# Score masks written by ScalarE, three gram blocks instead of four, and a key scaling split around the residual sum

**Trace summary.** One profiled execution on the slowest core, in us unless ns is written; L12 is line 12 of the kernel. 1 busy time (PEld: TensorE's weight loads), 2 busy tenths in 40 slices (PEclk: granted clock), 3 DMA queues, 4 the chain that ended last, 5 costly groups with the idle time before them and its releaser, 6 DMA issues.

```text
span 1807.4 us, 35363 instructions
## 1 busy us (share of the span) xinstructions
PE 1732.8 (96%) x12177; PEld 1560.3 (86%) x12177; DVE 1271.2 (70%) x3001; ACT 736.9 (41%) x1542; POOL 643.7 (36%) x504
## 2 busy tenths in 40 slices
PE   7999999999999998899999999999999999999998
PEld 6888988889889878798898988898989987887887
DVE  4567777677777676667766666776666687876776
ACT  4444443434434353333343334443333444444443
POOL 0111111111111116444444454444455416655665
PEclk9999999999999998999999999999999999999999
DMA  5000101001001041111111111111111131121100
GB/s 170 1 27 27 42 26 37 27 26 41 26 26 38 19 157 36 40 43 48 48 38 46 36 45 46 33 45 38 44 46 46 33 112 50 36 71 36 35 13 24
DMA packets 102371, 80.41 MB, mean 44 GB/s; under 512 B 9617, under 2 KB 100885, under 8 KB 101781
## 3 DMA queue, kind: packets, MB, share of 16 engines
q1 hardware_dynamic: 102292, 79.41, 15.2%
HBM read 41.62 MB, written 16.78 MB: 32 GB/s over the span
## 4 chain that ended last, share of the span: by engine, by line
PE 82%; DVE 10%; issue 3%; ACT 2%; DMA 1%; POOL 1%; SPq 1%; DVEq 0%; POOLq 0%; ACTq 0%
PE b_proj L509 28%; PE b_out L509 19%; PE b_score L509 18%; PE b_pv L509 10%; PE b_pv L745 3%; PE b_misc L509 2%; DVE keys L1522 2%; DVE U L1285 1%; PE b_misc L587 1%; DVE keys L1508 1%; DVE summed L1434 1%; ACT prob L1056 1%; DVE qT L1688 1%; DMA xin<-in_x_dram 1%; ACT k_sq L1022 0%
## 5 line engine op out<-in xcount | busy, mean ns | idle before, releaser
L509 PE MATMUL b_proj<-hT,weights 128*128 128x256 f32 x3456 | 433.9, 285 | 11.6 <-DVE keys L1508 11.5
L509 PEld LDWEIGHTS b_proj<-hT,weights 128*128 128x128 f32 x3456 | 421.3, 192 | 14.5 <-issue 14.1
L509 PE MATMUL b_out<-weights,U 128*128 128x512 f32 (+1 forms) x2048 | 394.9, 346 | 3.3 <-DVE summed L1435 3.3
L509 PEld LDWEIGHTS b_out<-weights,U 128*128 128x128 f32 x2048 | 313.4, 189 | 75.5 <-issue 16.0
L1751 POOL TENSOR_TENSOR prob<-prob,sm 128x512 f32<-128x512 f32 x128 | 141.6, 1127 | 576.1 <-DVE sm L1405 384.6
L509 PEld LDWEIGHTS b_score<-keys,qT 128*128 128x128 f32 x2048 | 248.1, 192 | 4.4
L509 PE MATMUL b_score<-keys,qT 128*128 128x64 f32 (+1 forms) x2048 | 245.9, 273 | 0.0
L1285 DVE TENSOR_TENSOR U<-b_pv,U 128x512 fp32r<-128x512 f32 x256 | 164.3, 683 | 89.1 <-ACT U L959 88.6
L959 ACT ACTIVATE U<-b_pv 128x512 fp32r<-128x512 f32 x256 | 140.1, 596 | 205.0 <-PE b_pv L509 204.1
L959 ACT ACTIVATE qT<-b_proj,norm_w 128x256 f32<-128x256 f32 x256 | 107.5, 471 | 141.0 <-PE b_proj L509 141.0
L509 PE MATMUL b_pv<-PT,V 64*128 64x256 f32 (+1 forms) x1152 | 154.5, 338 | 6.9 <-DVE U L1285 4.0
(11 more groups left out here) (164 smaller groups left out, 2384.9 us busy)
## 6 DMA issues: line engine op xcount, KB each, us to landing
mask_rot<-qT SPq DMA_DIRECT2D x256, 64.0 KB, 2.0
xin<-in_x_dram SPq DMA_DIRECT2D x16, 256.0 KB, 2.8
res<-in_x_dram SPq DMA_DIRECT2D x16, 256.0 KB, 2.8
x_scratch<-summed SPq DMA_DIRECT2D x32, 128.0 KB, 2.1
y_scratch<-ln_out SPq DMA_DIRECT2D x32, 128.0 KB, 2.0
xin<-y_scratch SPq DMA_DIRECT2D x16, 256.0 KB, 2.7
res<-y_scratch SPq DMA_DIRECT2D x16, 256.0 KB, 2.7
mask_rot<-keys SPq DMA_DIRECT2D x64, 64.0 KB, 2.0
```

The costliest lines, as they stand in the source:

```text
L509: return nc.tensor.matmul(dst, lhsT, rhs, start=start, stop=stop, skip_group_check=True)
```

**Old kernel.**

- median of three runs: 1811.28 us
- the profiled execution: 1809.52 us, span 1807.4 us
- TensorE matmul busy: 1732.8 us, 96%
- VectorE busy: 1271.2 us, 70%
- ScalarE busy: 736.9 us, 41%
- GpSimd busy: 643.7 us, 36%
- chain that ended last: TensorE 82%, VectorE 10%, ScalarE 2%
- granted TensorE clock, mean: 0.992

**Reference program.**

```python
# cross attention (16 heads), then the residual
scores = jnp.einsum('bhtd,bhsd->bhts', q, k) / scale
scores = jnp.where(mask, scores, -jnp.inf)
attn = jax.nn.softmax(scores, axis=-1)
x = x + jnp.einsum('bhts,bhsd->bhtd', attn, v)...reshape(...) @ Wo
# self attention (16 query heads, 4 key heads); q and k are RMS-normed over all heads together
q = rmsnorm(h @ wq, qnorm_w); k = rmsnorm(h @ wk, knorm_w)
q, k = rope(q), rope(k)
scores = jnp.where(causal, einsum('bhqd,bhkd->bhqk', q, k) / sqrt(DH), finfo.min)
o = softmax(scores) @ v ... @ wo
# then: router, top 2 of 8 experts, gated FFN, residual
```

**Patch.** Masks by ScalarE, gram blocks, key scaling.

From the second tile on, the two mask matmuls of a tile are gone. ScalarE writes the mask straight into the score bank (`seed_scores`), two steps ahead, between the evictions of U's first and second half, and the scores accumulate on it. ScalarE's small operation that staged a mask row per tile in cross attention goes away too. The gram matrix keeps three blocks of 128x128: as it is symmetric, one off-diagonal block is dropped and the other taken twice (`twice_w`), so the gram product has three block products in place of four, and the preparation makes half a row block less. In self attention the first of the two halves of the key scaling is issued ahead of the residual sum (`tail_sum`), the second stays behind it.

```diff
             def project_gram(g):
...
                 for m in range(KD):
-                    for k in range(KD):
+                    for k in range(m, KD):
                         last = mm3(b_proj[0][:, m * GTOK:(m + 1) * GTOK],
                                    lambda l: gram[:, l, k, m * P:(m + 1) * P],
-                                   lambda l: hT[:, l, k, :], first=k == 0, final=k == KD - 1)
+                                   lambda l: hT[:, l, k, :], first=k == m, final=k == KD - 1)
...
             def scores(ph, n, g, t):
...
                 for b in range(2):
-                    need(pe, s["shifted"], 2 * n + b - 1)
                     dst, tok = b_score[b], base + b * S
-                    if ph == CROSS:
-                        mm(pairs_of(dst[:]), first_row[:], mask_row[:, t % 2, b * S:(b + 1) * S]
+                    if not is_first(n):
+
+                        pe.wait_ge(s["seeded"], 2 * n + b - 1)
+                    elif ph == CROSS:
+                        mm(pairs_of(dst[:]), first_row[:], mask_row[:, b * S:(b + 1) * S]
                            .unsqueeze(1).to_broadcast([P, NPAIR, S]), start=True, stop=False)
...
+            def seed_scores(ph, n):
+
+                s = att[ph]
                 if is_there(n, TILES):
+                    for b in range(2):
+                        act.wait_ge(s["shifted"], 2 * (n - 1) + b + 1)
+                        dst = pairs_of(b_score[b][:])
+                        if ph == CROSS:
+                            last = nc.scalar.activation(
+                                dst, mask_all[:, bass.ds(n * P + b * S, S)].unsqueeze(1).to_broadcast([P, NPAIR, S]),
+                                ACT.Copy, scale=-MASKED, bias=MASKED)
+                        else:
+                            last = copy(dst, causal_b[:].unsqueeze(1).to_broadcast([P, NPAIR, S]))
+                        last.then_inc(s["seeded"], 1)
...
                 u_high(ph, n, 0)
+                seed_scores(ph, n + 2)
                 u_high(ph, n, 1)
...
-            def k_scale(g, slot):
+            def k_scale(g, slot, halves=range(2)):
...
                 u_low(ph, n, 0)
                 before_ = (t - 1) % STEPS, it - (1 if t == 0 else 0)
                 ch = None
+                if ph == SELF and there and t % 2 == 0:
+                    k_scale(ahead, slot, (0,))
                 if type(n) is not int or n > 0:
                     ch = tail_sum(ph, n - 1, *before_)
                 if ph == SELF and there:
                     if t % 2:
                         turn(ahead, gi, slot, range(1, 2))
                     else:
-                        k_scale(ahead, slot)
+                        k_scale(ahead, slot, (1,))
                 u_low(ph, n, 1)
```

More of the change, by code:

```diff
@@ L163, in build @@
         any_valid = sb("any_valid", [P, B])
-        mask_row = sb("mask_row", [P, 2, P], BF16)
+        mask_row = sb("mask_row", [P, P], BF16)
         eye_f = sb("eye_f", [P, P])
@@ L167, in build @@
         first_row = sb("first_row", [P, P], BF16)
-        causal_f = diag[0:S, 1, 0:S]
+        causal_f = diag[:, 1, 0:S]
         causal_b = sb("causal_b", [P, S], BF16)
@@ L180, in build @@
         before = sb("before", [P, E, E])
+        twice_w = sb("twice_w", [P, 1])
         stat6 = sb("stat6", [P, CT, 6])
@@ L218, in build @@
         BOTH = ["x_in0", "x_in1", "r_in0", "r_in1", "sum_st0", "sum_st1", "norm_rows", "hT_ps", "hT_hi",
-                "hT_lo", "proj_ps", "proj_ev", "score_ps", "row_max", "shifted", "expd", "row_sum", "probs",
+                "hT_lo", "proj_ps", "proj_ev", "seeded", "score_ps", "row_max", "shifted", "expd", "row_sum", "probs",
                 "pT_ps", "pT_hi", "pT_lo", "pv_ps", "u_hi", "u_lo", "out_ps", "tail"]
@@ L226, in build @@
         pr = sems("prep", ["consts", "wkvT_ps", "wkvT", "wqT_ps", "wqT", "fold_ps", "fold_hi", "fold_lo",
-                           "gramT_ps", "gramT", "gram_part", "gram_hi", "gram_lo", "hi_s", "lo_s", "lo_wo", "hi_e", "lo_e", "lo_wd", "rt_w", "normT_ps", "normT"])
+                           "gramT_ps", "gramT", "gram_part", "gram_hi", "gram_lo", "twice", "hi_s", "lo_s", "lo_wo", "hi_e", "lo_e", "lo_wd", "rt_w", "normT_ps", "normT"])
         ex = sems("e", ["y_in0", "y_in1", "x_in0", "x_in1", "st0", "st1", "norm_rows", "scaled", "T_ps", "h_full",
@@ L230, in build @@
                         "act", "a_hi", "a_lo", "down_ps", "added", "init"])
-        N_CONSTS = 21 * 16
+        N_CONSTS = 22 * 16
         def rsqrt(ch, var, v, t, y, n, eps=None):
@@ L280, in split_views, with gram_blocks @@
             return [(dst, src)]
+        def gram_blocks():
+            return (((slice(0, P), ln_w[:, 0, 0:1]),),
+                    ((slice(0, P), twice_w[:]), (slice(P, D), ln_w[:, 0, 1:2])))
         def is_first(c):
@@ L453, in _ @@
                          .to_broadcast([P, B * S])).then_inc(consts_in, 16)
-            for dst, src in ((causal_f, causal), (cos_t[0:RD], rope[0, :, 0:S]), (cos_t[RD:P], rope[0, :, 0:S]),
+            for dst, src in ((causal_f[0:S], causal), (causal_f[S:P], causal),
+                             (cos_t[0:RD], rope[0, :, 0:S]), (cos_t[RD:P], rope[0, :, 0:S]),
                              (sin_t[0:RD], rope[2, :, 0:S]), (sin_t[RD:P], rope[2, :, 0:S]),
@@ L538, in gram_weights @@
                         for m in range(KD):
-                            last = mm(b_score[m][:, 0:D], mask_rot[:, j % 2, (2 * i + m) * P:(2 * i + m + 1) * P],
-                                      mask_rot[:, j % 2, 2 * i * P:2 * i * P + D],
+                            n = (m + 1) * P
+                            last = mm(b_score[m][:, 0:n], mask_rot[:, j % 2, (2 * i + m) * P:(2 * i + m + 1) * P],
+                                      mask_rot[:, j % 2, 2 * i * P:2 * i * P + n],
                                       start=j == 0 and i == 0, stop=j == NPAIR - 1 and i == 1)
@@ L712, in scores @@
                     pe.wait_ge(s["cT"], g + 1)
-                    pe.wait_ge(s["mask_st"], n + 1)
+                    if is_first(n):
+                        pe.wait_ge(s["mask_st"], 1)
                 else:
@@ L989, in rows_high, with stage_first_mask @@
                 copy(hT[:, 0], b_misc[:].rearrange("p (k c) -> p k c", k=KD)).then_inc(s["hT_hi"], 1)
-            def stage_mask(n, slot):
-                s = att[CROSS]
-                if is_there(n, TILES):
-                    need(act, s["score_ps"], 2 * (n - 1))
-                    nc.scalar.activation(mask_row[:, slot, :], mask_all[:, bass.ds(n * P, P)], ACT.Copy,
-                                         scale=-MASKED, bias=MASKED).then_inc(s["mask_st"], 1)
+            def stage_first_mask():
+                nc.scalar.activation(mask_row[:], mask_all[:, 0:P], ACT.Copy, scale=-MASKED, bias=MASKED
+                                     ).then_inc(att[CROSS]["mask_st"], 1)
+            def seed_scores(ph, n):
+                s = att[ph]
+                if is_there(n, TILES):
+                    for b in range(2):
[8 more added lines that the diff above has]
+                        last.then_inc(s["seeded"], 1)
             def ctx_copy(g, slot):
@@ L1139, in step @@
                     ctx_copy(ahead, slot)
-                if ph == CROSS:
-                    stage_mask(n + 2, t % 2)
                 t1 = (t + 1) % STEPS
@@ L1183, in attention @@
                     act.wait_ge(consts_in, N_CONSTS)
-                    stage_mask(0, 0)
-                    stage_mask(1, 1)
+                    stage_first_mask()
                     ctx_copy(0, 0)
@@ L1200, in attention @@
                         read_pair(ph, 1, 1, j)
+                seed_scores(ph, 1)
                 for t in range(STEPS):
@@ L1231, in _ @@
             act.wait_ge(pr["gram_part"], NPAIR)
-            for m in range(KD):
-                copy(gram[:, 0, m, :], b_score[m][:, 0:D], scale=ln_w[:, 0, m:m + 1]).then_inc(pr["gram_hi"], 1)
+            act.wait_ge(pr["twice"], 1)
+            for k, blocks in enumerate(gram_blocks()):
+                for c, scale in blocks:
+                    last = copy(gram[:, 0, k, c], b_score[k][:, c], scale=scale)
+                last.then_inc(pr["gram_hi"], 1)
             attention(SELF)
@@ L1292, in constants @@
                 nc.vector.memset(eye2_b[S:P], 0.0)
-                nc.vector.memset(causal_b[S:P], 0.0)
                 dve.wait_ge(eye_in, 16)
@@ L1299, in late_constants @@
                 dve.wait_ge(consts_in, N_CONSTS)
-                nc.vector.tensor_copy(causal_b[0:S], causal_f)
+                nc.vector.tensor_copy(causal_b[:], causal_f)
                 nc.vector.reduce_max(any_valid[:], mask_all.rearrange("p (b s) -> p b s", b=B), AX_X
@@ L1518, in k_scale @@
                 dve.wait_ge(s["rotated"], CLEARS + ROTS * g + 1)
-                for r in range(2):
+                for r in halves:
                     rows = slice(r * RD, (r + 1) * RD)
@@ L1522, in k_scale @@
```

(11 more changed lines are left out.)

**Effect.** Change in run time: -2.4%.

The change takes the median from 1811.05 us to 1766.53 us (1765.27 to 1769.85), 44.5 us less. The ratio of the times is 0.9759, with a 95% interval of 0.9742 to 0.9776, which is 40.6 to 46.7 us. The profiled execution took 1766.91 us.

What follows compares the result with a forecast made beforehand. TensorE, busy for 96% of the span, was taken to bound both attention stages. The terms 26 + 6.5 + 1.5 + 7 - 4 gave about 37 us less, so 1774 us, with a range of 1763 to 1788 us.

Steps and rivals of the forecast that it cites:

- matmuls that left TensorE's queue: Both attentions: two mask matmuls of 0.21 us for each of 31 tiles, 124 in all, leave TensorE, so 26 us.
- The three gram blocks: Gram product of a group: three of twelve matmuls in 1.68 us go, 0.4 us in 16 groups, 6 to 7 us.
- The gram's preparation: Preparation of the gram: may give 1 or 2 us more.
- The key scaling: Even self attention steps: half, 1.2 us, fills VectorE's 1.05 us gap; U comes earlier, 7 of 8.3 us waiting goes.
- ScalarE's room: Two bank writes per tile, about 0.55 us each, some 68 us, fit ScalarE's 3.63 us idle; no TensorE wait.
- The strongest way to the other side: Slow score bank writes delay U's second half 1.2 us in 62 steps, cost 74 us, about 1848 us; slower 0.03.
- Waits that grow, 4 us: TensorE coming sooner waits longer, first for keys read by VectorE, 10.8 us already; 3 to 5 us taken off.

**Why the prediction was right, and where its sum was not.**

The prediction was a gain of about 37 us, to 1774 us, with a range of 1763 to 1788 us. The kernel took 1766.53 us, a gain of 44.5 us. The direction and the mechanism held. The sum was short for three reasons: it lacked a term of about 5 us in the experts, it took off 4 us for waits that didn't grow, and it priced the key scaling some 3 us too low. The masks, the gram product and its preparation together gave some 3 us less than their terms. Without the term that nobody foresaw the time would have been about 1771 us.

**Main cause: matmuls that left TensorE's queue.** TensorE is busy 96% of the span before and after, so what it no longer does is gained. With the masks alone on ScalarE the kernel took 1785.85 us against 1811.47 us, 25.6 us less. In the profile the scores of a tile take 3.49 us in place of 3.92 in self attention and of 3.87 in cross attention, which is 25 us for 31 tiles in each. The prediction said 26 us from 124 mask matmuls of 0.21 us. The two attentions gave 22.7 us of it in that profile (606.3 to 595.8 us and 790.2 to 778.0 us), with 1.5 us lost to a lower clock at the end of cross attention.

**The three gram blocks: right.** Predicted were 6 to 7 us, from a quarter of the 1.68 us that the row of the product lasted; from start to start the product of a group went from 1.51 to 1.16 us, 0.35 us in each of 16 groups, 5.6 us, and with these blocks alone self attention took 6.9 us less.

**The gram's preparation: wrong, and small.** Predicted were 1 to 2 us; the stretch stayed at 20.7 and 20.6 us. TensorE's waits in it for the low parts of the gram went from 1.5 to 2.9 us and those for ScalarE's copies from 0.3 to 1.2 us, so the 2.4 us of TensorE's work that left (17.6 to 15.2 us busy) came back as waiting.

**The key scaling: right in its mechanism, mis-sized.** Half of the scaling was to move into the gap ahead of the residual sum, so that U's low parts end earlier and most of TensorE's 8.3 us of waiting for them goes, 7 us. That wait is gone. But the stretch from the output projection to the transposes, 3.56 and 3.77 us in turn in 14 even steps, became 2.89 to 2.93 us, together 10 us; why this is more than the 8.3 us of waiting is open. The split alone made the kernel 15.6 us faster, of which some 5 us are a pause in the experts that is told below. The sum starts at most 0.2 us later, 3.24 to 3.33 us after the output projection begins in place of 3.10 to 3.32, and TensorE waits for it 3.3 us in 16 times, as before.

**ScalarE's room: right.** The writes into the score banks take 0.605 us each and two in a row 1.12 us, so 69 us in all where 68 were predicted, and no wait for them stands in TensorE's list. When each was made twice, the time was 1767.24 us, no slower than with one. The strongest way to the other side, a second half of U held up by 1.2 us in every step, therefore fails even with twice the writes. The Trainium skill (ScalarE: Activation LUTs, "What ACT_TABLE_LOAD costs") gives 186 ns plus 0.833 ns per element for an operation with immediate scale and bias, by which 512 elements would be an estimated 0.61 us; the rows agree.

**Waits that grow, 4 us: they didn't.** They were to come first of all from the keys that VectorE reads ahead of the projections. That wait is 11.5 us in 15 times before and after, so the reads came earlier by as much as TensorE did. Nor did cross attention give anything back in its steps: 26 of them, between the starts of the transposes of probabilities, took 496.18 us before (101.60 to 597.78) and 486.26 us after (102.35 to 588.60), 0.38 us less a step, which is what the scores alone left. What cross attention lost is 1.5 us at its very end. From the transposes of its last tile to the preparation of the gram it took 15.2 us before and 16.7 us after; there the granted clock was 0.70 from 636.0 to 641.6 us, partly at the lower of its two levels (1.2 GHz), behind 2.0 us in which TensorE stood idle. Before the change it stood idle as long (2.07 us), and the clock stayed at 1.00. The drop is in the profile with the masks alone too, but not in the one with each mask written twice, so no run shows that the change causes it.

**The term that was missing: 5.7 us in the experts.** Before the change VectorE stood 5.27 us without an instruction at the turn of the experts' loop and TensorE waited 3.78 us for it. TensorE's granted clock, 1.00 from 1640 to 1650 us, was 0.77 in the next 10 us, which hold that wait, and 0.89 in the 10 us behind them. After the change the stop is 0.45 us and the experts take 256.6 us in place of 262.3. Three instructions of VectorE that clear an unused tile, put ahead of that loop in the old kernel, did the same with nothing of the change in it: 1804.78 us against 1809.55 us, and 256.7 us for the experts. The same three behind the loop left the time at 1809.26 us. So about 5 us of the measured gain are the place of a loop in VectorE's program, and belong to no part of the change as such. This also explains why the parts alone, 25.6, 12.0 and 15.6 us, add up to 53.2 us, more than the whole: the pause of about 5 us goes once in the whole, but once with the gram blocks and once more with the key scaling when they stand alone. The masks alone had taken 1.2 us off the experts as well. The 2 to 3 us of excess that are left are no more than the measurements leave open, about 2.5 us on either side for each part.

Stage by stage, the profile of the changed kernel gives 10.2 us in cross attention, 28.3 us in self attention and 5.7 us with the experts, less 1.5 us that this execution took longer to its first scores: 42.7 us, and the spans differ by 42.3 us.

**What to carry to other kernels.**

Where TensorE is busy nearly without a gap, look for matmuls that only prepare a bank or repeat a symmetric block, and ask which engine stands idle at a point where the bank is already free: here two writes of 0.6 us per tile cost ScalarE nothing that showed. Where two operations stand in one queue and the second is waited for, put half of the first into the gap ahead. And when stages that a change doesn't touch become faster or slower, look for "issue" in the waits of every engine, and shift the program by a few real instructions in a control run before crediting the change.

**What the runs showed of the hardware.**

VectorE stopped at the turn of a loop with nothing to wait for that the profile shows, and a shift of three instructions took the stop away. Its loop of 332 instructions (counted in the trace, from turn to turn) stopped 5.27 us in the kernel before. With three more instructions ahead of it (the three cleared columns, or the gram blocks alone), with five more (the split key scaling alone) and with seven more (the whole change) it stopped 0.45 to 0.5 us. The stop, 5.1 to 5.5 us, was in all four profiles of programs with the loop at its old place. With one instruction fewer (the masks alone) VectorE stood on both sides of the loop's first operation, 3.23 and 1.59 us; the profile puts the first of the two down to a product of TensorE. In the profile's DMA part the queue for instructions named q14 moved 35 packets before and 30 after, 34 with the three instructions behind the loop and 29 with them ahead. The Trainium skill (Runtime: NRT & Kernel Launch, "Instruction fetch mechanics") says that instructions are loaded in blocks of 256 and that a jump out of the two blocks at hand must wait for a load. By that a loop of 332 instructions can lie in two blocks or three, depending on where it starts, and a shift of three could decide which. No run here shows the size of a block or where one begins, so this cause of the stop is argued and not shown.

An operation of VectorE beside GpSimd can stretch: in cross attention one operation on two elements per partition took 0.89 to 1.07 us in each of 14 pairs of steps, before and after alike, where its like takes 0.17 us, and each time it ended with GpSimd's scaling of the probabilities (at 303.60 us in one pair before, at 300.00 us in one after). Which of two small operations meets it varies: the stretch is 1.07 us in 5 of the 14 pairs before and in 2 after. No run took GpSimd's work away to prove the cause.
